# Products with the values taken four steps at a time, in every second attention block

## The diff under test

Products with the values are no longer taken in every block for the two steps before. They are taken in the odd blocks alone, for four steps: the two of the block before and the two of the block itself. Even blocks have none. The two products that were left over at the end of a sequence and of the stage go into its last block. The reciprocals of the four quarters, so far two and two, are now one in blocks 6 and 2 and three in blocks 7 and 3, all behind the block's second reduction.

```diff
-INVERT_AT = {6: (0, 1), 7: (2, 3), 2: (0, 1), 3: (2, 3)}
+INVERT_AT = {6: (0,), 7: (1, 2, 3), 2: (0,), 3: (1, 2, 3)}
...
                             quarters = INVERT_AT.get(t, ()) if not (first and u < 0) else ()
-                            for q in quarters[:1]:
-                                invert(b, u, q) if u >= 0 else invert(b - 1, 7, q)
                             if known(last, pb):
                                 maximum(b, pb, mb)
                             if t == SHIFT_AT and known(last, p + 1):
                                 shift_row(b, p + 1)
-                            for q in quarters[1:]:
+                            for q in quarters:
                                 invert(b, u, q) if u >= 0 else invert(b - 1, 7, q)
...
                             if known(last, pb):
                                 max_scores(b, pb, mb)
-                            if s > 0:
-                                times_v(b, s - 2)
-                                times_v(b, s - 1)
-                            elif not first:
-                                times_v(b - 1, 62)
-                                times_v(b - 1, 63)
+                            if t % 2:
+                                for step in range(s - 2, s + 2):
+                                    times_v(b, step)
                             if t == SHIFT_AT or t in SUM_AT:
                                 pe.wait_ge(exp_done, b * 64 + (s + 2))
...
                 batches(pe, one)
-                times_v(NB - 1, 62)
-                times_v(NB - 1, 63)
                 denominators(NB - 1, 7)
```

## The computation

```python
qk = x @ W_qk + b_qk; q, k = (qk[..., 0], qk[..., 1])
v = (x @ W_v + b_v).reshape(b, s, H, D_HEAD)
sim = jnp.einsum('bihd,bjhd->bhij', q, k) * scale
attn = jax.nn.softmax(sim, axis=-1)
o = jnp.einsum('bhij,bjhd->bihd', attn, v)
y = _layernorm(o @ W_out + b_out, ln_gamma, ln_beta)
s = (y + x) * RSQRT2
...
out = x + s * silu(moe(x))
```

## The kernel as it stood

| | |
|---|---|
| median of three runs | 1959.16 us (1957.05 to 1960.81) |
| profiled execution, time | 1960.15 us |
| profiled execution, span | 1958.2 us |
| mean granted TensorE clock | 0.954 of full |
| TensorE (PE) busy | 1762.1 us, 90% |
| GpSimd (POOL) busy | 1497.0 us, 76% |
| VectorE (DVE) busy | 1271.6 us, 65% |
| ScalarE (ACT) busy | 924.2 us, 47% |
| 700 to 900 us of the span | PE 198.06, POOL 177.50, DVE 135.16, ACT 97.76 us busy of 200 |

### Its profile

One profiled execution on the slowest core, in us unless ns is written; L12 is line 12 of the kernel. 1 busy time (PEld: TensorE's weight loads), 2 busy tenths in 40 slices (PEclk: granted clock), 3 DMA queues, 4 the chain that ended last, 5 costly groups with the idle time before them and its releaser, 6 DMA issues. The chain is left out here.

```text
span 1958.2 us, 35153 instructions
## 1 busy us (share of the span) xinstructions
PE 1762.1 (90%) x10549; PEld 1057.9 (54%) x10550; DVE 1271.6 (65%) x2059; ACT 924.2 (47%) x1480; POOL 1497.0 (76%) x904
## 2 busy tenths in 40 slices
PE   6569999999999999999999999999999958888840
PEld 6435555555555555555555555555555447777730
DVE  6666666666676566666666676666676236666658
ACT  4314554455445445544554454445445425555544
POOL 2048998899899889978997998889878935666643
PEclk9759999999999999999999999999999979999975
DMA  9110000000000000000000000000000023333346
GB/s 268 41 41 5 11 9 12 20 9 6 14 21 11 13 16 11 9 12 19 10 7 14 20 10 15 15 10 11 1 12 1 1 65 110 113 113 110 109 120 185
DMA packets 119907, 78.37 MB, mean 40 GB/s; under 512 B 10954, under 2 KB 113762, under 8 KB 119538
## 3 DMA queue, kind: packets, MB, share of 16 engines
q1 hardware_dynamic: 99760, 50.87, 9.4%
q0 software_dynamic: 8704, 17.91, 2.7%
q10 hardware_dynamic: 11332, 7.97, 1.3%
HBM read 44.37 MB, written 32.09 MB: 39 GB/s over the span
## 5 line engine op out<-in xcount | busy, mean ns | idle before, releaser
L714 POOL TENSOR_TENSOR psum<-psum,probs 128x1024 f32<-128x1024 f32 x384 | 913.5, 2379 | 129.1 <-ACT probs L756 105.3
L813 DVE TENSOR_REDUCE mx<-mxb 128x2 f32<-128x1024 f32 x512 | 621.2, 1213 | 440.6 <-PE mxb L926 440.2
L756 ACT ACTIVATE probs<-st 128x1024 f32<-128x1024 f32 x512 | 497.6, 1024 | 322.5 <-PE st L978 316.7
L992 PE MATMUL ov<-probs,V 128*64 128x512 f32 x2048 | 497.0, 606 | 3.4 <-ACT o_raw L763 3.0
L854 DVE RECIPROCAL rsum<-rsum 128x128 f32<-128x128 f32 x256 | 238.8, 936 | 40.9 <-ACT rsum L769 40.9
L926 PE MATMUL mxb<-kh,qh 64*128 64x512 f32 x1024 | 236.5, 457 | 30.3 <-DVE mx L813 20.3
L992 PEld LDWEIGHTS ov<-probs,V 128*64 128x64 f32 x2048 | 124.7, 136 | 240.4 <-issue 215.2
L1206 POOL DMA_INDIRECT y_scratch<-ys,xs x136 | 132.0, 970 | 123.7 <-DVE ys L1366 98.8
L976 PE MATMUL st<-qh,kh 64*128 64x512 f32 x1024 | 204.9, 396 | 0.0
L976 PE MATMUL st<-qh,kl 64*128 64x512 f32 x1024 | 203.3, 393 | 0.0
L978 PE MATMUL st<-mT,ones_k 64*128 64x512 f32 x1024 | 203.0, 392 | 0.0
(11 more groups left out here) (214 smaller groups left out, 2378.1 us busy)
## 6 DMA issues: line engine op xcount, KB each, us to landing
xs<-slot_scratch SPq DMA_DIRECT2D x136, 64.5 KB, 1.8
r<-y_scratch SPq DMA_DIRECT2D x32, 256.0 KB, 3.3
xin<-in_L_attn_x SPq DMA_DIRECT2D x8, 512.0 KB, 5.4
xn_scratch<-xnorm ACTq DMA_DIRECT2D x8, 512.0 KB, 5.9
xb<-xn_scratch SPq DMA_DIRECT2D x8, 512.0 KB, 5.0
att_scratch<-y SPq DMA_DIRECT2D x8, 512.0 KB, 3.2
yq<-att_scratch SPq DMA_DIRECT2D x16, 256.0 KB
xnq<-xn_scratch SPq DMA_DIRECT2D x16, 256.0 KB
```

The source lines that it names most:

```text
L714: nc.gpsimd.tensor_tensor(psum8[:, u % 2, :], a0, probs[:, (8 * u + kt) % NP, :], ALU.add).then_inc(acc_done, 1)
L756: nc.scalar.activation(probs[:, s % NP, :], st[:, s % 2, :, :], ACT.Exp, scale=SCALE).then_inc(exp_done, 1)
L813: nc.vector.tensor_reduce(mx[:, :, m // 2, m % 2], mxb[:, :, :], AX.X, ALU.max).then_inc(mx_free, 1)
L992: last = pe.matmul(ov[head(j), :], V[:, kt, c0:c0 + DH], probs[:, s % NP, half(j)], start=(kt == 0), stop=(kt == NKT - 1))
```

## Measured

Change in run time: +3.6%.

The kernel after takes 2029.78 us (median of four runs, 2028.59 to 2031.18) beside 1959.53 us before: ratio 1.036, interval 1.0342 to 1.0378. It is 70.3 us slower. The forecast was 2038 us, range 2010 to 2062.

The account below looks back on a forecast made before the run. TensorE was taken to set the time in the attention stage, with slack on VectorE, ScalarE and GpSimd. 1959 us plus 98 of stalls less 19 saved by joining gave 2038 us, range 2010 to 2062.

Parts of the forecast that it names:

- The wait for the reduction: Even blocks of attention with a projection: max product to max product takes 1.89 us against 1.21 between, stalling TensorE 0.68 us each.
- 98 us of stalls: TensorE's new waiting in the attention stage: some 12 us per batch, 95 to 100 us over eight batches.
- transposes of x: Even blocks with this side work: a TensorE stall of about 1.1 us is left in each.
- value projection: Even blocks with this side work: they behave like those with a projection, a 0.68 us stall each.
- The wait for the exponential in block 6: Block 6: TensorE also waits for the second exponential, ending 1.39 us after the last max product began; stall about 1.1 us.
- The gain of joining: Products with the values, two groups made one: saves about 0.15 us per pair of blocks, 128 pairs, 19 us.
- Moving reciprocals costs nothing: Reciprocals on VectorE, moved to one and three per block: no cost, as long blocks have room for three.
- The way to the other side: Reduction's loop hidden by side work or work running ahead, only saved switching left: 1940 us; faster by over 0.2%: 4%.

## Afterwards

### Why the prediction was right, and where it was off

**The main cause.** The change makes TensorE wait where the products with the values used to cover the time. Max products go to one tile, and each waits for VectorE's 1.23 us reduction of the one before. In even blocks the last max product of a block and the first of the next are now apart only by side work, and TensorE's waits for the reduction rose from 20.3 to 65.3 us, in the attention from 2.3 us in one wait to 47.2 us in 86. In block 6 it also waits for an exponential ahead of the shift's transpose, 31.6 us in 31 waits that were not there. Runs bear out both. With the reduction cut to a quarter of its columns in both kernels, the difference between the orders fell from 70.3 to 33.4 us (1973.88 against 1940.51 us). With blocks 5 and 6 as before and the full reduction, the kernel took 1995.66 us, 32 us less of a loss. With both done at once the new order lay 9.8 us above the old one (with the same short reduction) instead of 70.3.

**The wait for the reduction: right mechanism, a loop taken too long.** The prediction put it at 1.89 us from the start of one max product to the next, hence 0.68 us lost where a projection of 0.88 us lies between. It contains 0.23 us from the reduction's end to the next max product, read in the setup (119.00 + 1.23 to 120.46). That max product did not wait for the reduction. Its row has no idle time: TensorE was at a projection until then. The next one, with no side work ahead of it, did wait, and shows the real restart. TensorE, then VectorE, in the kernel before:

```profile
119.91 0.63 PE L916 MATMUL aux<-xt_lo,wqk_hi 128*128 128x512 f32 x1
120.46 0.79 PE L926 MATMUL mxb<-kh,qh 64*128 64x512 f32 x2
122.58 0.80 PE L926 MATMUL mxb<-kh,qh 64*128 64x512 f32 x2 [1.32 <-DVE mx L813]
```

```profile
121.30 1.23 DVE L813 TENSOR_REDUCE mx<-mxb 128x2 f32<-128x1024 f32 x1 [1.07 <-PE mxb L926]
```

The reduction ends at 122.53, and the max product starts 0.05 us later. In the attention after, it starts 0.05 us after the reduction's end as well (961.31 to 961.36), the loop is 1.72 us, and the loss 1.72 - 1.21 = 0.51 us. This is the step that failed in size. It is the main reason why the forecast of 98 us of stalls was too much: 60 blocks with a projection waited 25.3 us in all, 0.42 us each, and 0.17 us too much in each of them makes 10 us. The seven with transposes of x waited 0.73 us each (0.8 us lost), where 1.1 us was forecast.

**A stall that was missed.** With a value projection as side work the prediction expected the same 0.68 us. Eight of 15 such blocks waited 0.41 us. In the other seven, one in each sequence but the first, VectorE is still at the statistics of the last output group and starts the reduction late (948.35, 1.38 us after the max product began), and TensorE waits 1.35 us, in the last 1.20. That is 0.9 us more each, some 6 us, and takes back part of the excess.

**The wait for the exponential in block 6: right.** Predicted about 1.1 us of loss; the transpose starts 1.44 us after the last max product instead of 0.33, 1.11 us, and the trace puts 1.05 us of it down to the exponential.

**The gain of joining: right, small.** Over a pair of blocks, the stretches from the last max product to the side work took 4.38 us before and 4.23 us after, 0.15 us in each of 128 places, 19 us. Max product to product with the values is 0.32 us from start to start, where successive matmuls of a projection stand 0.22 apart (960.32 to 960.54); the first matmul of a projection behind a max product takes 0.35 to the next (959.97 to 960.32). The Trainium skill, TensorEngine Tiling (Array Packing), section Key Properties, says that changing the tiling mode drains TensorE. By that rule each group of products pays an entry and an exit, and the trace agrees, with 0.1 us at such a change and as much again on the first matmul of a projection behind it. With both new waits removed, TensorE's busy time in the new order was 11.2 us lower, close to 0.14 x 96 = 13.

**The sum.** 76.6 us of new idle time; 0.06 to 0.09 us more for each of 116 new waits, as the first matmul behind a wait no longer overlaps the one before it (1.11 lost where the row shows 1.05, 0.51 where it shows 0.42), 7 to 10 us; together 84 to 87 us of stalls, where the forecast had 98. Less 19 us for the joining: 65 to 68 us. The span grew by 69.0 us, the forecast had 98 - 19 = 79.

**"Moving reciprocals costs nothing": not so, and it depends on the order.** Moved alone in the kernel before, they cost 4 us (1961.33 against 1957.76 us), since three in a row delay a reduction in short blocks. In the new order the move pays: with the reciprocals put back to two and two the kernel took 2039.03 us, 11 us more of a loss, since one of them then stands ahead of the reduction that TensorE waits for. So the forecast's 79 us stands for the products' order alone, which with the reciprocals of before cost 81.4 us. That it is so near is chance: it counted no such reciprocal, and its loop was too long.

**The way to the other side.** A loop hidden after all, with 1940 us, was the strongest alternative. Even with both waits removed by a shorter reduction and the old order in blocks 5 and 6, the kernel took 1950.21 us, 9.8 us more than the old order with the same short reduction (1940.51 us). Waits for ScalarE's copy of the outputs, for an exponential and of "issue" then rose by 17 us and ate the gain of joining. The copy's wait is part of the new order; how much of the other two is stays open.

### What to carry to other kernels

Work that sits between two uses of a single buffer is cover: before it is gathered elsewhere, measure from start to start the loop of write, drain and next write, and compare it with what stays between. Joining small products saved 0.15 us a place here and uncovered a loop of 1.72 us. The Trainium skill, Perfetto Trace Analysis, section Matmuls, wants independent matmul groups to rotate through PSUM banks so that evacuation overlaps the next group; the trace agrees from the other side, as the tile of the max products has one buffer and its evacuation became TensorE's wait. Take the latencies of such a loop from a row that shows the wait in its bracket: where the engine was busy with something else until the start, the interval is no latency (0.23 us so read, 0.05 us in fact). And keep the draining engine's other work behind the step that the bottleneck waits for.

### What the runs showed of the hardware

- The same loop of max product, reduction and next max product takes 2.12 us in the setup (120.46 to 122.58, no side work between), where the granted clock was 0.50 (1.2 GHz), and 1.72 us in the attention at 2.4 GHz. The reduction takes 1.23 us in both, starts 0.04 to 0.05 us behind the max product, and the next max product starts 0.05 us behind it. All the difference lies in the matmul (0.79 against 0.40 us).
- Stalls of 0.4 to 1.4 us in almost every even block did not lower TensorE's granted clock: TensorE was busy 467.18 us of 500 to 1000 us after (495.74 before), and the clock there was 0.99 (1.00 before). In the attention of the kernel after it fell three times, to 0.62 from 704 to 708 us, 0.60 from 894 to 898 and 0.58 from 1273 to 1277, each just behind the longer idle time of a change of sequence (2.16, 1.84 and 1.82 us, ahead of the max products at 702.76, 893.21 and 1272.97). TensorE's timeline at the first, where matmuls of 0.39 us take 0.65:

```profile
702.76 0.50 PE L924 MATMUL mxb<-kh,qh 64*128 64x512 f32 x2 [2.16 <-issue]
...
704.88 0.65 PE L974 MATMUL st<-qh,kl 64*128 64x512 f32 x2
```

The kernel before has such short falls too (granted clock 0.66 from 676 to 680 us).
